# A transformer block with routed experts: silu and a q/k cast on ScalarE, q/k projections at gate/up steps 6 to 8, eight staged weight pieces

### What does this kernel compute?

```python
h = concatenate([patch_conv(x) + pos, quantised_table[x_txt]], axis=1)
h = h + attention(layernorm(h))          # 12 heads of 16, Chebyshev position bias
y = layernorm(h)
shared_out = (silu(y @ shared_gate) * (y @ shared_up)) @ shared_down      # inner width 384
p = sigmoid(y @ router_w + routing_bias)                                  # 3 experts, the best 2 kept
combine_w = the two kept p, divided by their sum
out_e = (silu(y @ routed_gate[e]) * (y @ routed_up[e])) @ routed_down[e]
return h + shared_out + sum over e of combine_w[e] * out_e
```

### What does the change do?

- ScalarE computes silu of the gate directly (it was the tanh of half the gate), and VectorE makes hid from it and up in one multiplication (it was two operations). The factors 0.5 in the gates and in the combine go away.
- The router's Exp stands after the last silu, and the gates that follow it (parts 1 to 5) stand among the first five score maxima of the next group, after the last group ahead of the final combines.
- The middle part of q and k is cast by ScalarE (it was VectorE). The lists of the gate/up steps are drawn together: q/k projections at steps 6 to 8 (9 to 11 before), the x2 transposes of tokens 3 and 4 at 9 and 10, those of x1 at 1 to 5.
- The first ten down products take the five token tiles of the shared expert first, then those of the first routed one. The copy of the next tokens waits for five combines (nine before).
- The prologue has eight staging buffers; pieces 4 to 7, the next tokens and the down weights are issued ahead of the first exchange. VectorE clears the constants first, splits piece 0 before it quantises, and pieces 1 to 7 after the q/k split.

```diff
--- before.py
+++ after.py
...
@@ -183,16 +183,18 @@
         def between(j):
-            return {0: [("ctx", 4)], 1: [("norm1", 2)], 2: [("x1", 0), ("norm1", 3)], 3: [("x1", 1), ("norm1", 4)],
-                    4: [("x1", 2), ("norm2", 3)], 5: [("x1", 3), ("norm2", 4)], 6: [("x1", 4)], 7: [("x2", 3)], 8: [("x2", 4)],
-                    9: [("qk", 0), ("qk", 1)], 10: [("qk", 2), ("qk", 3)], 11: [("qk", 4), ("qk", 5)],
-                    13: [("router", 0)], 15: [("logits", 0), ("gates", 0)], 16: [("gates", 1)], 17: [("gates", 2)],
-                    18: [("gates", 3)], 19: [("gates", 4)], 20: [("gates", 5)]}.get(j, [])
...
+            return {0: [("ctx", 4), ("norm1", 2)], 1: [("x1", 0), ("norm1", 3)], 2: [("x1", 1), ("norm1", 4)],
+                    3: [("x1", 2), ("norm2", 3)], 4: [("x1", 3), ("norm2", 4)], 5: [("x1", 4)],
+                    6: [("qk", 0), ("qk", 1)], 7: [("qk", 2), ("qk", 3)], 8: [("qk", 4), ("qk", 5)],
+                    9: [("x2", 3)], 10: [("x2", 4)], 13: [("router", 0)], 15: [("logits", 0), ("gates", 0)]}.get(j, [])
...
+        def among_maxima(s):
+            return [("gates", s + 1)] if s < 5 else []
         NORMED_EARLY = 2
...
         def among(s):
@@ -216,7 +218,13 @@
...
                 bank = 2 if u < WITH_VALUES - 1 else 7 if u < WITH_VALUES + len(SLOT) else 5 if u == E * T - 2 else 2
-            return v // 2, v % 2 + 2 * (u // FIRST), bank
+            if u < FIRST:
+                return v % T, v // T, bank
+            return v // 2, v % 2 + 2, bank
...
+        def added_before(u):
+            t, e, _ = unit(u)
+            return next(i for i in range(u) if unit(i)[:2] == (t, e - 1)) + 1
...
@@ -322,11 +329,11 @@
...
             sp.dma_start(pick[:], a["pick"]).then_inc(late_loaded, 16)
+            for i in range(4, 8):
+                sp.dma_start(w_stage[i], a["w_split"][i]).then_inc(w_loaded[i], 16)
+            load_tokens(1)
+            sp.dma_start(w_down[:], a["w_down"]).then_inc(down_loaded, 16)
             exchange(0)
-            for i in range(4, 8):
-                sp.wait_ge(w_split, i - 3)
-                sp.dma_start(w_stage[i % 4], a["w_split"][i]).then_inc(w_loaded[i % 4], 16)
-            sp.dma_start(w_down[:], a["w_down"]).then_inc(down_loaded, 16)
...
@@ -428,7 +434,7 @@
...
                 if not (isinstance(n, int) and n == 0):
-                    comb_done.wait(act, n - 1, FIRST - 1)
+                    comb_done.wait(act, n - 1, T)
                 quant.wait(act, n)
@@ -439,6 +445,10 @@
...
                                      ).then_inc(qk_high.handle, 1)
...
+            def mid_qk(n, i):
+                qk_sub.wait(act, n, i + 1)
+                nc.scalar.activation(qk_part(i, 1), qk_rest_of(i), ACT.Copy).then_inc(qk_mid.handle, 1)
@@ -459,12 +469,12 @@
...
-            def tanh(g, j):
+            def silu(g, j):
                 gu_done.wait(act, g, 2 * j + 1)
                 if j >= 2:
-                    hg_done.wait(act, g, j - 1)
-                nc.scalar.activation(th[:, j % 2], ps[:, GU_BANKS[j % 3][0], 0:HALF], ACT.Tanh, scale=0.5
-                                     ).then_inc(tanh_done.handle, 1)
+                    hid_done.wait(act, g, j - 1)
+                nc.scalar.activation(sg[:, j % 2], ps[:, GU_BANKS[j % 3][0], 0:HALF], ACT.Silu
+                                     ).then_inc(silu_done.handle, 1)
...
@@ -518,7 +531,7 @@
...
                 for j in range(2 * EC):
-                    tanh(g, j)
+                    silu(g, j)
                     for what, i in between(j - 1):
@@ -527,12 +540,14 @@
...
                             copy_logits(g)
-                        if what == "logits":
-                            router_exp(g)
                         if what == "x1" and left:
...
                             high_qk(g + 1, i)
+                            if i % 2:
+                                mid_qk(g + 1, i - 1)
+                                mid_qk(g + 1, i)
+                router_exp(g)
@@ -593,11 +608,10 @@
...
                 if i >= 2:
+                    qk_mid.wait(dve, n, i - 1)
                     qk_low.wait(dve, n, i - 1)
...
                                        ALU.add, ALU.subtract).then_inc(qk_sub.handle, 1)
-                qk_sub.wait(dve, n, i + 1)
-                v.tensor_copy(qk_part(i, 1), qk_rest_of(i)).then_inc(qk_mid.handle, 1)
@@ -679,20 +693,16 @@
...
                     r_step.wait(dve, g, 8)
-                    v.scalar_tensor_tensor(rt[:, 7], w, 0.5, rt[:, 6, :, 2].unsqueeze(2).broadcast_to([P, T, 3]),
-                                           ALU.mult, ALU.mult)
+                    v.tensor_tensor(rt[:, 7], w, rt[:, 6, :, 2].unsqueeze(2).broadcast_to([P, T, 3]), ALU.mult
+                                    ).then_inc(r_step.handle, 1)
...
                 hf, ec = j // EC, j % EC
-                bg, bu = GU_BANKS[j % 3]
-                tanh_done.wait(dve, g, j + 1)
-                v.scalar_tensor_tensor(hg[:, j % 2], th[:, j % 2], 1.0, ps[:, bg, 0:HALF], ALU.add, ALU.mult
-                                       ).then_inc(hg_done.handle, 1)
-                hg_done.wait(dve, g, j + 1)
+                silu_done.wait(dve, g, j + 1)
                 gu_done.wait(dve, g, 2 * j + 2)
-                v.tensor_tensor(hid[:, ec, HALF * hf:HALF * (hf + 1)], hg[:, j % 2], ps[:, bu, 0:HALF], ALU.mult
-                                ).then_inc(hid_done.handle, 1)
+                v.tensor_tensor(hid[:, ec, HALF * hf:HALF * (hf + 1)], sg[:, j % 2], ps[:, GU_BANKS[j % 3][1], 0:HALF],
+                                ALU.mult).then_inc(hid_done.handle, 1)
@@ -700,21 +710,37 @@
...
                 down_done.wait(dve, n, u + 1)
-                if e:
-                    comb_done.wait(dve, n, u)
-                v.scalar_tensor_tensor(h2[:, t], ps[:, bank, 0:D], rt[:, 7, t, e - 1:e] if e else 0.5,
-                                       h2[:, t] if e else h1[:, t], ALU.mult, ALU.add).then_inc(comb_done.handle, 1)
+                if not e:
+                    v.tensor_tensor(h2[:, t], ps[:, bank, 0:D], h1[:, t], ALU.add).then_inc(comb_done.handle, 1)
+                    return
+                comb_done.wait(dve, n, added_before(u))
+                if u == T:
+                    r_step.wait(dve, n, 9)
+                v.scalar_tensor_tensor(h2[:, t], ps[:, bank, 0:D], rt[:, 7, t, e - 1:e], h2[:, t], ALU.mult, ALU.add
+                                       ).then_inc(comb_done.handle, 1)
...
                 c = slice(WPIECE * i, WPIECE * (i + 1))
-                v.tensor_tensor(w_lo[:, :, c], w_stage[i % 4], w_hi[:, :, c].bitcast(F32), ALU.subtract
+                v.tensor_tensor(w_lo[:, :, c], w_stage[i], w_hi[:, :, c].bitcast(F32), ALU.subtract
                                 ).then_inc(w_split, 1)
...
             v.memset(qk_parts[:].rearrange("p t s (b c) -> p (t s b) c", c=PAD)[:, :, S:PAD], 0.0)
...
+            v.memset(mx[:], 0.0)
+            v.memset(v_txt[:, :, :, HD:32], 0.0)
+            v.memset(v_img[:, :, :, HD:32], 0.0)
+            v.memset(ctxi[:], 1.0).then_inc(clear_done, 1)
+            dve.wait_ge(clear_done, 1)
+            v.memset(v_txt[:, :, :, HD:HD + 1], 1.0)
+            for q in range(4):
+                rows = slice(32 * q, 32 * q + IMG)
+                ins = v.memset(v_img[rows, :, :, HD:HD + 1], 1.0)
+            ins.then_inc(consts_ready, 1)
+            dve.wait_ge(consts_ready, 1)
@@ -730,6 +756,7 @@
...
             dve.wait_ge(pos_ready, 1)
+            low_weights(0)
             for k in range(4):
@@ -739,26 +766,14 @@
...
-            v.memset(mx[:], 0.0)
-            v.memset(v_txt[:, :, :, HD:32], 0.0)
-            v.memset(v_img[:, :, :, HD:32], 0.0)
-            v.memset(ctxi[:], 1.0).then_inc(clear_done, 1)
-            dve.wait_ge(clear_done, 1)
-            v.memset(v_txt[:, :, :, HD:HD + 1], 1.0)
-            for q in range(4):
-                rows = slice(32 * q, 32 * q + IMG)
-                ins = v.memset(v_img[rows, :, :, HD:HD + 1], 1.0)
-            ins.then_inc(consts_ready, 1)
-            dve.wait_ge(consts_ready, 1)
-            low_weights(0)
             for t in range(T):
...
                 split_qk(0, i)
-                if i % 2:
-                    low_weights(1 + i // 2)
+            for i in range(1, 8):
+                low_weights(i)
@@ -769,11 +784,11 @@
...
                     maxima(g, s)
+                    if not first:
+                        for _, k in among_maxima(s):
+                            gates(g - 1, k)
                 neg_low(g)
                 values(g)
-                if first:
-                    for i in range(4, 8):
-                        low_weights(i)
                 for i in range(4):
@@ -827,6 +842,8 @@
...
             group(G - 1, left=0)
+            for k in range(1, 6):
+                gates(G - 1, k)
             for u in range(E * T):
@@ -947,14 +964,12 @@
...
                 if t >= 3 and left:
```

(34 more changed lines are left out.)

### What did one profiled run look like?

The page is one execution under the profiler, slowest core; times in us unless marked ns, Lnnn a source line. Parts: engine busy times, 40 slices in busy tenths (PEclk is TensorE's granted clock), DMA queues, the critical chain, the costliest instruction groups (busy, mean ns, idle before and its releaser), DMA issues.

```text
span 866.6 us, 19983 instructions
## 1 busy us (share of the span) xinstructions
PE 806.0 (93%) x7156; PEld 670.4 (77%) x7156; DVE 630.3 (73%) x1777; ACT 263.1 (30%) x641; POOL 125.3 (14%) x174
## 2 busy tenths in 40 slices
PE   3658899999989999999989999899998999999998
PEld 2435799858977788878888589786897778986998
DVE  5646897678875897758866788567887589765863
ACT  2223441143303442133311533024330344215230
POOL 2302120210202210211202102021020221010000
PEclk8558999999999999999999999899999999999999
DMA  7261022100401013000220104010040001300000
GB/s 222 78 225 41 2 69 69 41 20 5 137 3 41 24 31 108 16 27 22 79 61 22 38 4 124 16 41 20 4 138 2 23 23 44 95 5 20 5 1 22
DMA packets 36784, 42.64 MB, mean 49 GB/s; under 512 B 9335, under 2 KB 33815, under 8 KB 36509
## 3 DMA queue, kind: packets, MB, share of 16 engines
q1 hardware_dynamic: 35163, 38.21, 14.5%
q0 software_dynamic: 1536, 3.15, 1.3%
HBM read 13.47 MB, written 4.27 MB: 20 GB/s over the span
## 4 chain that ended last, share of the span: by engine, by line
PE 75%; DVE 16%; issue 5%; DMA 1%; ACT 1%; SPq 1%; POOL 1%; DVEq 0%; ACTq 0%; POOLq 0%
PE ps L846 32%; PE ps L991 20%; PE ps L899 7%; PE ps L902 4%; PE ps L929 4%; DVE hg L690 3%; PE ps L925 3%; DVE xn L579 2%; PE ps L940 1%; PE ps L852 1%; DVE x1t L589 1%; DVE x1t L588 1%; PE ps L890 1%; DVE hid L694 1%; DVE stats L566 1%
## 5 line engine op out<-in xcount | busy, mean ns | idle before, releaser
L846 PE MATMUL ps<-x2t,w_hi 128*128 128x320 f32 (+2 forms) x1200 | 302.1, 316 | 0.9 <-DVE x2t L589 0.9
L846 PE MATMUL ps<-x2t,w_lo 128*128 128x320 f32 (+2 forms) x800 | 240.6, 310 | 0.0
L846 PEld LDWEIGHTS ps<-x2t,w_hi 128*128 128x128 f32 (+1 forms) x1200 | 202.1, 185 | 5.2 <-issue 1.2
L991 PE MATMUL ps<-w_down,hid 128*128 128x192 f32 x960 | 193.4, 343 | 6.1 <-DVE hid L694 5.6
L991 PEld LDWEIGHTS ps<-w_down,hid 128*128 128x128 f32 x960 | 155.3, 192 | 18.5 <-DVE hid L694 6.8
L846 PEld LDWEIGHTS ps<-x2t,w_lo 128*128 128x128 f32 (+1 forms) x800 | 148.1, 185 | 2.3
L466 ACT ACTIVATE th<-ps 128x320 f32<-128x320 f32 x192 | 83.9, 437 | 137.8 <-PE ps L846 136.9
L690 DVE SCALAR_TENSOR_TENSOR hg<-th,ps 128x320 f32<-128x320 f32 x192 | 93.0, 484 | 30.2 <-ACT th L466 27.0
L694 DVE TENSOR_TENSOR hid<-hg,ps 128x320 f32<-128x320 f32 x192 | 93.6, 487 | 20.0 <-PE ps L846 0.5
L448 ACT ACTIVATE hid<-ps 128x612 f32<-128x612 f32 x96 | 65.4, 681 | 110.5 <-PE ps L902 110.5
L612 DVE TENSOR_REDUCE mx<-ps 128x4 f32<-128x612 f32 x96 | 76.2, 793 | 27.0 <-PE ps L902 21.9
(11 more groups left out here) (111 smaller groups left out, 1003.8 us busy)
## 6 DMA issues: line engine op xcount, KB each, us to landing
q_stack<-qk_parts SPq DMA_DIRECT2D x48, 160.0 KB, 3.1
k_stack<-qk_parts SPq DMA_DIRECT2D x48, 160.0 KB, 3.0
q_stack<-qk_parts SPq DMA_DIRECT2D x48, 80.0 KB, 2.1
k_stack<-qk_parts SPq DMA_DIRECT2D x48, 80.0 KB, 2.1
hid<-in_w_split SPq DMA_DIRECT2D x8, 458.0 KB, 6.3
patches<-in_patches SPq DMA_DIRECT2D x8, 384.0 KB, 3.0
out<-h SPq DMA_DIRECT2D x8, 384.0 KB
w_down<-in_w_down SPq DMA_DIRECT2D x1, 1152.0 KB, 11.1
```

The lines of the kernel that those rows point to most:

```text
L846: ins = mm(out, l, r, start=(i == 0), stop=(i == 4))
L991: ins = mm(ps[:, bank, 0:D], hid[:, CH * e + c, P * t:P * (t + 1)], w_down[:, CH * e + c], start=(c == 0), stop=(c == CH - 1))
```

### How long did it take before?

| what | before |
| --- | --- |
| time, median of 3 | 868.7 us |
| the profiled execution's time, its span | 868.46 us, 866.6 us |
| TensorE matmul busy | 806.0 us (93%) |
| VectorE busy | 630.3 us (73%) |
| ScalarE busy | 263.1 us (30%) |
| GpSimd busy | 125.3 us (14%) |
| chain that ended last | TensorE 75%, VectorE 16%, issue 5% |
| TensorE waits: for the first q/k stacks, for the first normalised tokens | 13.7 us, 9.2 us |
| TensorE busy from 197.3 to 216.0 us (early gate/up steps of the second group), granted clock | 17.77 of 18.70 us, 1.00 |
| TensorE busy from 52.1 to 75.2 us (first scores), granted clock | 20.00 of 23.10 us, 0.61 |

### What was predicted before the run?

It took TensorE's waits at the start and VectorE's order in each group's first third of gate/up steps as the bounds: 868.7 - 14 - 4 + 5 + 3 = 858.7, given as 858 us, 8 in 10 between 848 and 867.

### Did it help?

Change in run time: -0.74%.

The changed kernel takes 861.48 us (median of 13 runs, 858.60 to 866.27), the kernel before 868.70 us (13 runs, 866.28 to 870.03): a ratio of 0.9926, with a 95% interval of 0.9907 to 0.9945. It is 7.2 us faster. The two profiled executions differ by 5.1 us of span: that of the changed kernel took 863.48 us, 2 us above its median, that of before 868.46 us, at its median.

The account below looks back on a forecast made before the run.

Parts of the forecast that it names:

- The gate/up steps: First third of each group's gate/up steps: with silu and q/k casts on ScalarE, TensorE sets the pace again, 14 us gained.
- in each of eight groups: Multiplier for the gate/up steps: about 1.7 us back in every one of eight groups, 14 us.
- The prologue: Before the groups: weight pieces staged in eight move into the wait for exchanged q/k stacks, constants cleared earlier; 4 us gained.
- The four pieces after the first scores: In the prologue: 4.56 us on the chain, to move into the exchange wait; part of the 4 us gain.
- The gates among the maxima: Score maxima: 14 small operations, 2.5 us at 0.18 us each, let 0.7 us a group through; 5 us lost in seven groups.
- The tail: After the last group nothing hides the gates: the first combine waits 3 us more.
- changing between Exp and Silu: Alternating the two functions on ScalarE: no row priced it, so the prediction put nothing.

### Why was the prediction right, and where its terms were not?

The forecast was 858 us (its sum is 858.7, which rounds to 859) in a range of 848 to 867 us, faster; the kernel measured 861.48 us against 868.70 us. The main cause is the one it named: silu on ScalarE takes an operation of 484 ns from every gate/up step of VectorE, whose order had held TensorE back in the early steps. Silu alone, put into the kernel before, takes 858.97 us against 868.21 us on the same chip, and in each of the six middle groups the stretch from gate/up step 0 to the logits' transposes after step 15 falls from 32.5 us to 30.6 us, 11 us in all. (Some 2.7 us of them were lost again in that execution's first scores, where the granted clock fell in three groups.) With tanh put back into the changed kernel, the time is 900.0 us; in its trace the six stretches are 34 us longer than in the changed kernel, about 23 us by VectorE's lag and 10 us by falls of the granted clock at TensorE's waits for it.

**The gate/up steps: 14 us were forecast, 7.4 us came.** The step that failed is "in each of eight groups", with 1.7 us each. The rows had been read from the second group and stood for all. The first group's stretch was 31.12 us before and 31.25 us after, the last one's, which prepares no next group, 24.35 us and 24.33 us: neither gave anything, and only six groups did (why the first had no lag was not tried; it has no combines of a group before it). In those six, 1.24 us came of the 1.7 us, because the new order of the lists takes part of it: with the old order and all else changed, the stretch is 30.6 us, not 31.26 us. With q/k products at step 6 TensorE still waits for the last x1 split, which VectorE finishes just before: from start to start the first q/k product comes 0.63 us behind the matmul ahead of it, with the old order 0.15 us. The forecast has no term for the lists. The cast on ScalarE, which it counted with silu as VectorE's relief, is worth 0.2 us a group: with it back on VectorE the stretch is 31.45 us.

**The prologue: 4 us were forecast, 1.5 us came.** That two stretches of VectorE's weight splitting leave the chain was right. The first, 1.11 us ahead of the first normalisation, gave its length: the normalisations start 1.10 us earlier and the first score by query 1.08 us. The four pieces after the first scores (4.56 us) gave 0.4 us. The step that failed is to take their length for the gain: another wait ends almost as late. The store of the negated maxima begins at 69.11 us, they are back at 73.57 us, and the first score by key starts at 73.71 us, where it was 75.18 us; before, their return was issued at 73.07 us, only 2.1 us ahead of that score.

**The gates among the maxima: 5 us were forecast, 0.8 us are seen.** The stretch from a group's first scores to the maxima's transposition is 18.2 us in the second group, before and after; in the last it went from 18.2 us to 19.0 us, and stayed 18.2 us with silu alone, where the gates did not move. In the groups between, it varies from 19.4 to 22.6 us in either kernel, so a cost of some tenths there can't be seen; over all eight groups it grew by 0.3 us in sum. The 14 small operations were priced well (0.16 to 0.25 us each in the tail); what was mis-sized is how much of them passes through to TensorE: in the second group VectorE is busy 16.8 of the 18.2 us with them and 15.9 us without, and TensorE waits for nothing. The 0.8 us of the last group are one operation. The last of the gates took 2.22 us there, against 0.17 us the seven other times, while a GpSimd operation of 2.21 us ran, and TensorE stood 0.78 us for the combine behind it (rows in the last section).

**The tail: 3 us were forecast, 3.9 us came.** The mechanism was right: the first combine waits 2.4 us more, where 3 us were forecast, and with the last group's gates at their old steps all of it comes back: 35.33 us from the last logits to the end, 858.37 us in all. 2.2 us are the wait itself; the rest was a fall of the granted clock in that run after TensorE had stood. The forecast put nothing for changing between Exp and Silu: a table load is 1.28 us. In the middle of the steps TensorE doesn't wait for it, even when there are two more in each group, as with silu alone; in the tail it is part of the wait. The Trainium skill ("ScalarE activation tables: per-element evaluation and per-set limits", "What a function is on this engine") gives 1283 ns for it, and the trace agrees: 1283 ns in each of the 17 loads. The late Exp saves those two loads a group; it bought nothing that shows, as ScalarE has room among the silus (0.44 us of a step of 1.5 us), and it cost the tail. The Trainium skill's rule to batch functions by table set ("ScalarE: Activation LUTs", "Table sets: the hidden batching unit") is what the late Exp follows.

The terms were too large on both sides, 18 us of gain for 8.9 us and 8 us of cost for 4.7 us, and partly cancel. That the sum lies within 4 us of the measurement is in part luck.

### What carries over to other kernels?

When an engine that is not the busiest sets the pace through its order, the gain of relieving it ends where the busiest engine's own pace begins, and only in those rounds of the pipeline where the lag exists: read the stretch in the first, a middle and the last round before multiplying. Moving work "to where there is room" needs the same look at the round that has no successor: what is hidden among the next group's scores stands bare in the tail. And when one part of a joined change lightens an engine, try the others without it: here the new order costs 0.7 us a group with silu, and with tanh the stretch was 35.2 us or more where the old order had 32.5 us.

### What was not expected of the hardware?

At the head of five loop rounds TensorE stands 1.2 to 1.8 us within or just behind the first scores, with nothing in the profile to wait for, in both kernels. Behind some of these halts, not all, TensorE is granted half its clock for a few microseconds (0.50 from 444.5 to 450.5 us in the changed kernel). Two loop heads of the changed kernel (the stretch and its us; busy us and instructions of TensorE, its weight loads, VectorE, ScalarE and GpSimd; granted clock, DMA share, GB/s):

```profile
441.50:457.00 15.50, 13.63 (x91) 11.42 (x92) 9.19 (x31) 1.64 (x3) 0.39 (x1) 0.78 0.02 4
```

```profile
240.50:256.00 15.50, 13.60 (x115) 11.48 (x116) 11.48 (x37) 1.45 (x3) 2.46 (x3) 1.00 0.05 12
```

At a mean clock of 0.78 the same 15.5 us hold 91 matmuls, at 1.00 they hold 115, and the stretch from first scores to the maxima's transposition took 22.6 us instead of 19.4 to 20.0 us. Which loop heads are hit differs from kernel to kernel (the fifth and sixth groups before, the fifth after). Falls of 1 to 3 us of this kind are of the size of the spread between runs of one kernel; that they make it was not tried.

A cast of 128x100 elements to bf16 took VectorE 1049 ns in the kernel before, more than twice the 427 ns of the cast of 128x512 (ScalarE takes 278 ns and 631 ns for the two). Most of that is no work: all 24 small casts began while a GpSimd operation of 1.16 us ran and ended 0.07 us behind it. In the kernel with silu alone six of them began 0.2 us later in that operation, took 0.87 us instead of 1.05 us, and ended 0.07 us behind it too.

```profile
217.30 0.43 DVE L600 CAST qk_parts<-qk_rest_txt 128x512 bf16<-128x512 f32 x1
...
217.80 1.17 POOL L388 TENSOR_TENSOR qk_parts<-qk_rest_txt,qk_parts 128x512 bf16<-128x512 f32 x1 [15.90 <-DVE qk_parts L600]
...
217.99 1.05 DVE L600 CAST qk_parts<-qk_rest_img 128x100 bf16<-128x100 f32 x1
```

The last gate of the changed kernel's last group is such a case too. Like the cast it reads and writes tiles outside the matmuls' banks `ps`; `hid<-sg,ps`, which reads them, took 488 ns in the 21 times that it met a long GpSimd operation and 487 ns in the others. In the second group the same gate took 0.17 us:

```profile
753.50 2.21 POOL L379 TENSOR_TENSOR h<-h,v_bias 128x960 f32<-128x960 f32 x1 [30.39 <-ACT h L440]
753.52 2.22 DVE L696 TENSOR_TENSOR rt<-rt 128x15 f32<-128x15 f32 x1
```

```profile
151.42 0.17 DVE L696 TENSOR_TENSOR rt<-rt 128x15 f32<-128x15 f32 x1
```

It took 2.22 us in the last group of all five kernels that have the gates among the maxima. That VectorE waits for GpSimd is read from these times; a kernel with the GpSimd operation moved was not tried.
